# Moving the next stage's aggregate in front of the stage's first first-layer group on TensorE

## What was changed

On TensorE the block that waits for `pts` and computes the aggregate of stage k+1 moves from behind `ffn1` 0 (and, where there are any, the second network's score rows or transpose) to directly behind `ffn2` 5 of stage k-1. No other engine's program is changed.

```diff
                     if step == 0 and has(it, k - 1):
                         ffn2(it, k - 1, MF - LAG2)
+                    if step == 0 and has(it, k + 1):
+                        pe.wait_ge(pt_ok, stage(it, k + 1, 1, 1))
+                        if layer(k + 1) > 0:
+                            pe.wait_ge(x_ok, stage(it, k - 3, 2, 2))
+                        if phase == 1 and has_group(it, q - 1):
+                            pe.wait_ge(l_low, group(it, q - 1, 2, 2))
+                            pe.wait_ge(l_high, group(it, q - 1, 2, 2))
+                        aggregate(pts, xs[(k + 1) % SLOTS], agg_ps)
                     if has(it, k):
                         ffn1(it, k, step)
                     if step == 0 and l1 and phase == 2:
...
                         if has(it, k + 1):
                             pe.wait_ge(pt_ok, stage(it, k + 1, 1, 1))
                         turn_probs(le1, l_pt)
-                    if step == 0 and has(it, k + 1):
-                        pe.wait_ge(pt_ok, stage(it, k + 1, 1, 1))
-                        if layer(k + 1) > 0:
-                            pe.wait_ge(x_ok, stage(it, k - 3, 2, 2))
-                        if phase == 1 and has_group(it, q - 1):
-                            pe.wait_ge(l_low, group(it, q - 1, 2, 2))
-                            pe.wait_ge(l_high, group(it, q - 1, 2, 2))
-                        aggregate(pts, xs[(k + 1) % SLOTS], agg_ps)
                     if step == 2 and first(it, k) and k == -1:
                         hidden_bias(1)
```

## What the kernel has to compute

```python
h = relu(layernorm(x))                       # x: (128, 128, 256), adj: (128, 128, 128)
for l in range(3):                           # first network, D = 256
    scores = leaky(si[:, :, None] + sj[:, None, :] + attn_b[l])
    attn = softmax(where(adj + eye > 0, scores, -inf))
    h1 = layernorm(h + attn @ h) * g1 + beta1
    ff = gelu(h1 @ W1[l] + b1[l]) @ W2[l] + b2[l]      # 256 -> 1024 -> 256
    h = layernorm(h1 + ff) * g2 + beta2
x = x + h
h = relu(layernorm(x))                       # second network
attn = softmax(where(adj == 0, -1e9, leaky(f1 + f2)))
x = x + elu(attn @ h)
```

## The kernel as it stood

| | |
|---|---|
| time, median of 3 | 2466.16 us |
| profiled execution, its own time | 2467.64 us |
| span of that execution | 2465.8 us |
| TensorE busy | 2400.0 us (97%) |
| VectorE busy | 2013.9 us (82%) |
| ScalarE busy | 2025.9 us (82%) |
| GpSimd busy | 1674.1 us (68%) |
| mean granted TensorE clock | 0.991 |

### Its profile

How to read it: one execution, slowest core, us unless ns; L and a number is a source line. 1 busy time by engine, 2 the same in 40 slices (tenths; PEclk the granted TensorE clock), 3 DMA queues, 4 the chain that set the end, 5 groups by cost and what they waited for, 6 DMA issues and landing times.

```text
span 2465.8 us, 48330 instructions
## 1 busy us (share of the span) xinstructions
PE 2400.0 (97%) x16104; PEld 1695.9 (69%) x16104; DVE 2013.9 (82%) x7199; ACT 2025.9 (82%) x4205; POOL 1674.1 (68%) x1610
## 2 busy tenths in 40 slices
PE   5999999999999999999999999999999999999995
PEld 3666767777677767777677776777767776677764
DVE  6777888788878888878887789878888878888867
ACT  4868788888887888788888788878897879887876
POOL 3546676668776787666866678766785768765774
PEclk9999999999999999999999999999999999999997
DMA  6111221113211232112311132212221113211211
GB/s 194 27 35 40 69 56 23 39 44 82 57 39 23 53 86 52 31 39 57 82 35 40 31 78 69 40 27 57 68 67 25 39 44 82 57 35 27 50 43 63
DMA packets 299385, 129.89 MB, mean 53 GB/s; under 512 B 211072, under 2 KB 297856, under 8 KB 299136
## 3 DMA queue, kind: packets, MB, share of 16 engines
q1 hardware_dynamic: 294640, 122.21, 21.0%
q10 hardware_dynamic: 4496, 4.60, 0.6%
HBM read 59.66 MB, written 16.78 MB: 31 GB/s over the span
## 4 chain that ended last, share of the span: by engine, by line
PE 82%; DVE 6%; ACT 6%; POOL 4%; issue 1%; DMA 0%; ACTq 0%; DVEq 0%; POOLq 0%; SPq 0%
PE psY L558 35%; PE psH L542 30%; PE psG L521 6%; PE psG L542 4%; PE psT L515 2%; PE psT L508 2%; PE psG L623 1%; PE psT L623 1%; ACT psH L753 1%; PE psT L510 1%; ACT ghi L753 1%; ACT rr L731 1%; ACT xs L731 1%; POOL rb L1325 1%; POOL xs L1300 1%
## 5 line engine op out<-in xcount | busy, mean ns | idle before, releaser
L558 PE MATMUL psY<-w2h,ghi 128*128 128x256 f16 x3072 | 838.0, 273 | 8.3 <-DVE rr L953 4.4
L558 PE MATMUL psY<-w2l,ghi 128*128 128x256 f16 x3072 | 837.9, 273 | 0.0
L558 PE MATMUL psY<-w2h,glo 128*128 128x256 f16 x3072 | 837.9, 273 | 0.0
L753 ACT ACTIVATE ghi<-psH,b1col 128x512 f16<-128x512 f32 x672 | 463.9, 690 | 312.4 <-PE psH L542 308.8
L943 DVE TENSOR_TENSOR glo<-psH,ghi 128x512 f16<-128x512 f32 x672 | 458.6, 684 | 253.7 <-ACT psH L753 253.6
L542 PE MATMUL psH<-hth,w1h 128*128 128x512 f16 x1344 | 510.4, 380 | 6.1 <-DMA htl<-nhl 5.9
L542 PE MATMUL psH<-htl,w1h 128*128 128x512 f16 x1344 | 510.3, 380 | 0.0
L542 PE MATMUL psH<-hth,w1l 128*128 128x512 f16 x1344 | 510.1, 380 | 0.0
L753 ACT ACTIVATE psH<-psH,b1col 128x512 f32<-128x512 f32 x672 | 444.9, 662 | 0.0
L558 PEld LDWEIGHTS psY<-w2h,ghi 128*128 128x128 f16 x3072 | 300.7, 98 | 105.0 <-DVE glo L943 8.2
L558 PEld LDWEIGHTS psY<-w2l,ghi 128*128 128x128 f16 x3072 | 300.8, 98 | 94.4
(11 more groups left out here) (190 smaller groups left out, 4716.5 us busy)
## 6 DMA issues: line engine op xcount, KB each, us to landing
x<-in_x_dram SPq DMA_DIRECT2D x32, 512.0 KB, 4.9
out_dram<-ob SPq DMA_DIRECT2D x30, 512.0 KB, 2.9
xin<-in_x_dram SPq DMA_DIRECT2D x28, 512.0 KB, 3.6
adj<-in_adj_dram SPq DMA_DIRECT2D x31, 256.0 KB, 3.3
adjin<-in_adj_dram SPq DMA_DIRECT2D x30, 256.0 KB, 4.0
xs<-in_x_dram SPq DMA_DIRECT2D x4, 512.0 KB, 10.5
x<-in_L_gnn_W_dram SPq DMA_DIRECT2D x4, 512.0 KB, 7.4
hth<-nhl SPq DMA_TRANSPOSE x96, 3.2
```

Of the source, the lines that this page charges most:

```text
L558: last = pe.matmul(psY[b // 2][:, b % 2 * D:(b % 2 + 1) * D], g[:, c, b * P:(b + 1) * P], w[:, l, c, :], start=(c == 0 and n == 0 and b % ...
L753: last = act.activation(dst, bank[:], ACT.Gelu, bias=b1col[:, layer(k), m:m + 1], scale=1.0 / WSCALE)
```

## On the chip

Run time went up by 4.4%.

The changed kernel takes 2576.66 us (2571.5 to 2579.02) beside 2466.15 us for the kernel before on the same chip: a ratio of 1.0445, interval 1.0429 to 1.046, 110.5 us slower. The span of the profiled execution is 2577.2 us and the mean granted TensorE clock 0.983, where it was 0.991.

The account below looks back on a forecast made before the run. TensorE was taken to bound the steady stages. Losses per stage summed to 12 us an iteration, 98 us over eight; taking a little less gave 2555 us, between 2515 and 2595.

Parts of the forecast that it names:

- Slower, by a sum of small losses per stage: Whole kernel: stage losses sum to 12 us an iteration, 98 us over eight; slower by over 2% given 0.85.
- The loop from gelu 0 to pts, aggregate, first group and gelu 0: Ordinary stage: the new order closes this path into a loop of 25.4 us against TensorE's 23.7 us.
- two stages at 0.9 us each: The two stages with the extra score rows: each loses about 0.9 us per iteration.
- one at 2.4 us: Stage where ScalarE also normalizes the next inputs: nothing given back, loop 26.7 against 24.3 us, 2.4 us lost.
- Three ordinary stages at 1.0 us: Three ordinary stages per iteration: each loses 1.0 us, after shorter ScalarE waits give back about 0.8.
- One stage at about 1.9 us: Stage before the one where ScalarE also normalizes the next inputs: about 1.9 us lost.
- About 3 us where TensorE already waited for pts: Boundary where TensorE already waits 0.5 us for pts before the change: about 3 us lost.
- Four stages with the transpose lose nothing: The four stages with the other network's transpose: they have slack and lose nothing.
- A little less, since the waits may overlap: Total: taken a little below the summed 98 us, since TensorE's waits may overlap with ones it has.
- The way to the other side: Earlier aggregate starts statistics, yb and normalization earlier; only late pts costs, about 4 us an iteration: 2495 us; within 2% 0.14.

## Review

### Why the prediction was right, and where its steps missed

**The main cause.** The change makes no engine do more; it cuts slack in loops between TensorE and the other engines, twice. The aggregate wants `pts` 1.29 us earlier, and gelu 0 of each stage runs 1.73 us later against all of TensorE's other groups. With `pts` made one step earlier in the changed order the kernel took 2514.65 us, and the old order with the same early `pts` 2458.71 us: 56 us of the 110.5 come without any wait for `pts`, from the late gelu (about 8 of them by the clock, which fell five times behind a wait for the residual `rr` and made the stage 27.59 us instead of 25.92). The other 55 us go when `pts` is early. About 9 of them are again the late gelu's, since the transposes that move with `pts` also fill waits for `glo` (12.0 us in the changed kernel, 1.2 with `pts` early; 2.8 and 0.9 in the old order). And 12 are TensorE's clock, as the run with the longest wait filled by dead matmuls showed (2564.68 us). The shares are those of these runs and do not add up exactly: where two loops are nearly equal, taking one away leaves the other.

**Slower, by a sum of small losses per stage: right.** The prediction was 2555 us with a range from 2515 to 2595; 2576.66 was measured. It summed 12 us for twelve stages, where 14.9 was read in the fourth of the eight iterations. The 2.8 us between them are mainly 1.7 for the clock behind the longest wait and 1.4 for two stages whose `pts` came later than forecast, less 0.5 at one that lost less. The first iteration lost only 5.4 us, and the eight together 110.5. The terms as forecast add up to 12.1 us, and eight times that is 97 us and not the 98 that it gave. It also has stages repeat every 23.6 to 25.8 us, where one of the twelve took 26.49.

**The loop from gelu 0 to pts, aggregate, first group and gelu 0: right at five of twelve boundaries.** Out of windows 0, 3, 6, 9 and 11 of that iteration the aggregate starts 0.05 us behind the end of `pts` (0.14 us was forecast), and the next gelu 0 comes 3.38 us behind that end (3.36 was forecast), except out of window 9, where the clock fell. At the other boundaries `pts` is there at least 0.20 us before the aggregate starts. The forecast named two stages at 0.9 us each and they lost 1.61, because ScalarE's path to `pts` became only 0.8 us shorter (23.33 to 22.54 us after gelu 0) and not the 1.5 implied. It named one at 2.4 us, which lost 1.87, as the path shortened by 0.5 us where nothing was to be given back.

**Three ordinary stages at 1.0 us: the size right, the wait another, by little.** They lost 1.04 us. But `pts` was not what TensorE waited for: it waited 0.24 us for `rr` and 0.46 us for `glo` 3. These waits stand upstream of the aggregate and are due to the late gelu, because TensorE now comes to the groups that need `rr` and `glo` 3 sooner after gelu 0. The loop through `pts` alone would have given 24.65 us there (21.27 from gelu 0 to the end of `pts`, and 3.38), and 24.70 was measured, so that the two loops are nearly equal and the agreement is in part luck. The prediction had the late gelu only as one part of the loop through `pts`. Putting second-layer group 6 ahead of the first first-layer group, with the aggregate left behind it, delays gelu 0 by 1.31 us and leaves `pts` wanted when it was; that alone took 2505.91 us, 38 us more than the old order, of which about 11 are a wait of that group's own.

**One stage at about 1.9 us: right, but with a wait beside it that was not forecast.** It lost 1.94 us, and 23.13 us from gelu 0 to the end of `pts` and 3.38 make its 26.51. Ahead of that lies a wait of 2.10 us for `rr`: the residual is there for TensorE 9.2 us behind gelu 0 in both kernels, and TensorE now comes to it 1.73 us sooner. With `pts` early that wait stays, and the stage still takes 25.92 us where it had taken 24.57. In four of the first seven iterations the clock fell behind that wait, and the stage took about 27.6 us, with the loop through `pts` no longer the last.

**About 3 us where TensorE already waited for pts: mis-sized.** It was 5.37 us more out of window 9 and 0.67 less out of the next, 4.70 together. Of it, 1.70 us is the half clock: behind the 2.41 us wait the aggregate took 2.62 us and a first-layer matmul 0.63 instead of 0.38. The term was worked out with durations at full clock. With the wait filled by dead work the boundary took 27.98 us instead of 29.68, and the kernel 12 us less; the two boundaries then lose 3.00 us together, so the clock is the whole of the miss. The Trainium skill, "TensorE: Matmul & The Clock Gate", section "HAM oscillation — how this bites in real kernels", describes waits, there for a DMA, behind which the next work starts at the slow level each time round. This trace agrees: it came at the dearest boundary of seven of eight iterations, at 1.7 us each.

**Four stages with the transpose lose nothing: right.** Three stayed at 25.82 us, and the fourth fell from 26.49 to 25.82, its old wait of 0.48 us having moved to the boundary before it.

**"A little less, since the waits may overlap": wrong way.** An overlap there was, in the stage where the 2.10 us for `rr` and the loop through `pts` together cost 1.94 us, but the clock and the two later `pts` outweighed it: 2576.66 us lies 21.7 us above the forecast.

**The way to the other side did not open.** It had the statistics and `yb` start earlier behind an earlier aggregate. VectorE takes the statistics behind `glo` 0, which hangs on gelu 0. In the first window of an iteration they started 3.94 us behind gelu 0 where it had been 3.93, with the sums ready for over 5 us. An earlier producer helps nobody when the consumer's queue holds something in front of it that the same change made late. Where `pts` did come clearly sooner after gelu 0, it was by another way: out of windows 1, 4 and 7 it fell from 23.09 to 21.36 us, as ScalarE lost a wait of 1.71 us for the second first-layer group, which no longer has the aggregate in front of it. Those stages have the second network's transpose and slack, and took 25.82 us all along.

### What to carry to other kernels

When one engine is near full and others answer it in loops, count every loop that starts at the work that is delayed, and not only the one through the operand that is wanted earlier; the wait that ends last may stand well upstream of the moved block. Ask for the block that is moved both what it needs sooner and whose start it delays, and measure consumers from the delayed start. If a path to an operand is late, move its producer into an idle slot first: here VectorE had 2.41 us idle in front of `glo` 6, and making `pts` in it, with its transposes one step earlier on TensorE, took 8.9 us off the old order and 62 us off the new one. And look beside a wait that shows: an aggregate that started 0.05 us behind `pts` was waiting too, though no gap in front of it was listed.

### What the runs showed of the hardware that was not expected

A wait of 2.1 to 2.4 us in an otherwise full TensorE was enough for the granted clock to fall to its lower level, 1.2 GHz, for a short stretch. Behind the 2.41 us wait of the changed kernel the mean over 4.9 us was 0.65, and behind the 2.10 us wait for `rr`, in the run with the early `pts`, 0.84 over 7.5 us. The fall is not the same each time. In the changed kernel the wait for `pts` out of window 9 (2.37 to 2.95 us) lowered the clock in all seven iterations that have it, but the wait of 2.1 to 2.2 us for `rr` in every other one of the first seven: the stage took 26.51 or 26.52 us in three of them and 27.59 to 27.67 in four. With `pts` early it fell in five of seven. A wait of 1.11 us between matmuls at full speed left the clock at full speed, and six dead matmuls in front of a wait made the kernel 12 us faster.
